# Gate arithmetic moved ahead of the scans, and a tail spread over the score banks

## What was changed

Five edits. On VectorE the gates of the next batch are computed between the last reciprocal of the forget gate and the scans, not behind the factors. On ScalarE the exponential that they need stands ahead of the last three attention exponentials of the cycle, not behind them. On ScalarE the hidden state is first copied from the PSUM banks to h_tok, and its squares are then taken from h_tok. In the tail the transposes of rank 1 go into the first scores' bank pair and two of the four last value products into the second's. In the tail VectorE, not GpSimd, adds the two ranks, and TensorE's order is changed to fit.

```diff
@@ -321,12 +321,8 @@
                 cycle(B - 2, p, B - 1, None, None)
             for p in range(PAIRS):
                 cycle(B - 1, p, None, None, None)
-            summed(LAST - 4, PAIRS - 5, B - 1)
             scaled(LAST, PAIRS - 1, 0)
-            summed(LAST - 3, PAIRS - 4, B - 1)
             scaled(LAST, PAIRS - 1, 1)
-            summed(LAST - 2, PAIRS - 3, B - 1)
-            summed(LAST - 1, PAIRS - 2, B - 1)
 
         @block.scalar
         def _(act):
@@ -364,13 +360,13 @@
 
             def hidden_tokens(q, bank=None):
                 act.wait_ge(s["h_ps"], q + 1)
-                for j in range(2):
-                    src = from_halves()[:, :, j, :] if bank is None else tile2(bank[:, j * 128:(j + 1) * 128])
-                    act.activation(tile2(sq[:, j * 128:(j + 1) * 128]), src, ACT.Square,
-                                   accum_out=ssq[:, j:j + 1]).then_inc(s["ssq_ready"], 1)
                 dst = row_halves(h_tok) if bank is None else h_tok[:, :]
                 src = from_halves() if bank is None else bank[:, 0:T]
                 act.activation(dst, src, ACT.Copy).then_inc(s["htok_ready"], 1)
+                act.wait_ge(s["htok_ready"], q + 1)
+                for j in range(2):
+                    act.activation(sq[:, j * 128:(j + 1) * 128], h_tok[:, j * 128:(j + 1) * 128], ACT.Square,
+                                   accum_out=ssq[:, j:j + 1]).then_inc(s["ssq_ready"], 1)
 
             def routed_t(q, bank=None):
                 act.wait_ge(s["xn2_ps"], q + 1)
@@ -415,11 +411,11 @@
                                bias=negmax[:, u * 4 + c:u * 4 + c + 1],
                                accum_out=den[:, u * 4 + c:u * 4 + c + 1]).then_inc(s["probs_ready"], 1)
 
-            def to_sbuf(n, p, r):
+            def to_sbuf(n, p, r, src=ps_tt):
 
                 act.wait_ge(s["pT_ps"], 2 * n + r + 1)
                 dst = probT[2 * (p % 2) + r][:, :].rearrange("p (i o q) -> p o i q", o=2, q=64)
-                act.activation(dst, ps_tt[:, :].rearrange("p (o i q) -> p o i q", o=2, q=64),
+                act.activation(dst, src[:, :].rearrange("p (o i q) -> p o i q", o=2, q=64),
                                ACT.Copy).then_inc(s["pT_ready"], 1)
 
             def cycle(b, p, q2, q1, q0):
@@ -449,6 +445,8 @@
                 exp(n, p, 1, 0)
                 if exists(n + 1) and p not in K_ON_DVE:
                     k_evac(n + 1, (p + 1) % PAIRS)
+                if q2 is not None and p == 4:
+                    gate_exp(q2)
                 for c in range(1, 4):
                     exp(n, p, 1, c)
 
@@ -456,8 +454,6 @@
                     forget_input(q1)
                 if q1 is not None and p == 2:
                     output_z(q1)
-                if q2 is not None and p == 4:
-                    gate_exp(q2)
                 if q0 is not None and p == 6:
                     forget_input(q0)
 
@@ -498,7 +494,7 @@
                 cycle(B - 1, p, None, None, None)
             for n in (LAST - 2, LAST - 1, LAST):
                 for r in range(2):
-                    to_sbuf(n, n % PAIRS, r)
+                    to_sbuf(n, n % PAIRS, r, ps_s[0] if r == 1 else ps_tt)
 
         @block.vector
         def _(dve):
@@ -706,11 +702,11 @@
                 g4 = gate[:, bass.ds(4 * b, 4)].rearrange("p (r o t) -> p r o t", r=2, o=1).to_broadcast([128, 2, 2, 2])
                 dve.tensor_tensor(f4, f4, g4, ALU.mult).then_inc(s["fac_ready"], 1)
 
-            def masked(n, b):
+            def masked(n, b, bank=ps_v):
                 dve.wait_ge(s["pv_ps"], n + 1)
                 if not (isinstance(n, int) and n == 0):
                     dve.wait_ge(s["osum_ready"], n)
-                dve.tensor_tensor(o_m[:, :], ps_v[:, :], seq(mask, b, 2 * T), ALU.mult).then_inc(s["om_ready"], 1)
+                dve.tensor_tensor(o_m[:, :], bank[:, :], seq(mask, b, 2 * T), ALU.mult).then_inc(s["om_ready"], 1)
 
             def finished(b):
                 dve.wait_ge(s["out_ps"], b + 1)
@@ -760,6 +756,9 @@
                     choose(q2)
                 if q1 is not None and p == 4:
                     forget_chunk(q1, 3)
+                if q2 is not None and p == 4:
+                    gates(q2)
+                if q1 is not None and p == 4:
                     scans(q1)
                     stabilized(q1)
                     denominators(q1)
@@ -771,8 +770,6 @@
                     factors(n - 1, (p - 1) % PAIRS, b if p >= 1 else b - 1)
                 if q0 is not None and p == 2:
                     moments_in(q0)
-                if q2 is not None and p == 4:
-                    gates(q2)
                 if q1 is not None and p == 4:
                     denominator_chunk(q1, 0)
                     denominator_chunk(q1, 1)
@@ -849,12 +846,21 @@
                 cycle(B - 2, p, B - 1, None, None)
             for p in range(PAIRS):
                 cycle(B - 1, p, None, None, None)
+            def summed(n, p):
+                dve.wait_ge(s["om_ready"], n + 1)
+                dve.tensor_tensor(o_sum[:, p * T:(p + 1) * T], o_m[:, 0:T], o_m[:, T:2 * T],
+                                  ALU.add).then_inc(s["osum_ready"], 1)
+
             masked(LAST - 4, B - 1)
             factors(LAST, PAIRS - 1, B - 1)
+            summed(LAST - 4, PAIRS - 5)
             masked(LAST - 3, B - 1)
-            masked(LAST - 2, B - 1)
+            summed(LAST - 3, PAIRS - 4)
+            masked(LAST - 2, B - 1, ps_s[1][:, 0:512])
+            summed(LAST - 2, PAIRS - 3)
             masked(LAST - 1, B - 1)
-            masked(LAST, B - 1)
+            summed(LAST - 1, PAIRS - 2)
+            masked(LAST, B - 1, ps_s[1][:, 512:1024])
             finished(B - 1)
 
         @block.tensor
@@ -1003,17 +1009,17 @@
                 if r == 1 or exists(n - 1):
                     pe.wait_ge(s["pT_ready"], 2 * n + r)
 
-            def to_keys(n, p, r):
+            def to_keys(n, p, r, banks=ps_t):
 
                 for i in range(8):
                     h, c, j = i // 4, i // 2 % 2, i % 2
                     for o in HALVES:
-                        last = pe.transpose(ps_t[o // 64][:, i * 64:(i + 1) * 64],
+                        last = pe.transpose(banks[o // 64][:, i * 64:(i + 1) * 64],
                                             prob[2 * (p % 4) + r][o:o + 64, h * 512 + j * T + c * 128:h * 512 + j * T + (c + 1) * 128],
                                             ident[o:o + 64, o:o + 64])
                 last.then_inc(s["pT_ps"], 1)
 
-            def values(n, p, v_done):
+            def values(n, p, v_done, bank=ps_v):
 
                 pe.wait_ge(s["v_ready"], v_done)
                 for r in range(2):
@@ -1022,7 +1028,7 @@
                         if r == 1 and c == 1 and exists(n + 4):
                             keys_wait(n + 2, 0)
                         for h in range(2):
-                            last = pe.matmul(ps_v[64 * h:64 * h + 64, r * T:(r + 1) * T],
+                            last = pe.matmul(bank[64 * h:64 * h + 64, r * T:(r + 1) * T],
                                              v_m[p][:, c * 128 + 64 * h:c * 128 + 64 * h + 64],
                                              probT[2 * (p % 2) + r][:, h * 512 + c * T:h * 512 + (c + 1) * T],
                                              start=(c == 0), stop=(c == 1))
@@ -1118,7 +1124,7 @@
                 if final:
 
                     project_gates(b)
-                    project_pairs(b, range(PAIRS - 5))
+                    project_pairs(b, range(PAIRS - 6))
                 if exists(n - 4):
                     if final:
                         ps_v_emptied(n)
@@ -1180,29 +1186,37 @@
                 cycle(B - 2, p, B - 1, None, None)
             for p in range(PAIRS):
                 cycle(B - 1, p, None, None, None)
-            to_keys(LAST - 2, PAIRS - 3, 0)
+
+            rank1 = (ps_s[0][:, 0:512], ps_s[0][:, 512:1024])
+
+            def keys(n, r):
+                pe.wait_ge(s["scaled_ready"], 4 * n + 2 * r + 2)
+                if n > LAST - 2:
+                    pe.wait_ge(s["pT_ready"], 2 * (n - 1) + r + 1)
+                elif r == 0:
+                    pe.wait_ge(s["pT_ready"], 2 * (n - 1) + 2)
+                else:
+                    pe.wait_ge(s["probs_ready"], 4 * (2 * LAST + 1))
+                to_keys(n, n % PAIRS, r, rank1 if r == 1 else ps_t)
+
+            keys(LAST - 2, 0)
+            keys(LAST - 2, 1)
+            project_pairs(B - 1, range(PAIRS - 6, PAIRS - 5))
             pe.wait_ge(s["om_ready"], LAST - 3)
             values(LAST - 3, PAIRS - 4, LAST + 1)
-            keys_wait(LAST - 2, 1)
-            to_keys(LAST - 2, PAIRS - 3, 1)
+            keys(LAST - 1, 0)
+            keys(LAST - 1, 1)
             project_pairs(B - 1, range(PAIRS - 5, PAIRS - 4))
-            keys_wait(LAST - 1, 0)
-            to_keys(LAST - 1, PAIRS - 2, 0)
+            pe.wait_ge(s["probs_ready"], 4 * (2 * LAST + 2))
```

(16 more changed lines are left out.)

## The program it belongs to

```python
# recurrence, per batch
i_gate = softcap(i_pre + input_bias); f_gate = -softplus(f_pre)
m_next = maximum(f_t + m, i_t)
i_s = exp(i_t - m_next); f_s = exp(f_t + m - m_next)
c = f_s * c + i_s * tanh(z_t); n = f_s * n + i_s
h = sigmoid(o_t) * (c / (n + EPS_N))
out = h / sqrt(mean(h * h) + EPS_RMS) * scale          # x = x + out
# router: hidden layer, layer norm, relu, logits
tp, ti = top_k(softmax(logits), 2); tp = tp / tp.sum(-1, keepdims=True)
gates = (one_hot(ti, 8) * tp[..., None]).sum(-2)
# each expert: 16 heads of 8
p = softmax(q @ k.T * scale); o = p @ v
acc = acc + (o @ ow.T + ob) * g[..., None]             # x = x + acc
```

## Baseline

| | |
|---|---|
| time, median of 3 runs | 1081.76 us (1080.79 to 1082.24) |
| the profiled execution's own time | 1082.55 us |
| its span in the profile | 1080.5 us, mean granted TensorE clock 0.95 |
| busy | TensorE 966.6 us, VectorE 893.9, ScalarE 825.2, GpSimd 697.5 |
| TensorE's score matmuls (L995) idle before them | 65.5 us, of it 51.3 until VectorE's write of xs (L717) |
| TensorE's value projections (L872 v_w) idle before them | 13.3 us, of it 10.0 until ScalarE's h_tok (L373) |
| tail, 1059.98 to 1077.53 us | TensorE's pieces in the timeline add up to 15.7 us of 17.55 |

### Profiler output for the unedited kernel

One profiled execution on the slowest core, in us unless ns is written; L12 is line 12 of the kernel. 1 busy time (PEld: TensorE's weight loads), 2 busy tenths in 40 slices (PEclk: granted clock), 3 DMA queues, 4 the chain that ended last, 5 costly groups with the idle time before them and its releaser, 6 DMA issues.

```text
span 1080.5 us, 33543 instructions
## 1 busy us (share of the span) xinstructions
PE 966.6 (89%) x12222; PEld 724.4 (67%) x12222; DVE 893.9 (83%) x2195; ACT 825.2 (76%) x2646; POOL 697.5 (65%) x850
## 2 busy tenths in 40 slices
PE   3678989899898998989899898998989899899997
PEld 2456766677666776767677676776766677677775
DVE  6688888989888888888989888888888988887762
ACT  2377969689696977969689696977969689697974
POOL 2156757667575775757668575775757667576765
PEclk8598999999899998989999898999989999999999
DMA  6000000000000000000000000000000000000000
GB/s 193 1 2 2 2 7 0 5 0 0 5 0 5 0 0 5 0 5 0 5 0 0 5 0 5 0 0 5 0 5 0 5 1 2 7 2 7 2 6 7
DMA packets 9503, 7.94 MB, mean 7 GB/s; under 512 B 1896, under 2 KB 8176, under 8 KB 9456
## 3 DMA queue, kind: packets, MB, share of 16 engines
q1 hardware_dynamic: 9024, 7.04, 2.1%
q10 hardware_dynamic: 432, 0.26, 0.1%
HBM read 5.20 MB, written 2.10 MB: 7 GB/s over the span
## 4 chain that ended last, share of the span: by engine, by line
PE 63%; DVE 18%; ACT 12%; issue 5%; POOL 1%; DMA 0%; DVEq 0%; POOLq 0%; ACTq 0%
PE ps_mv L872 20%; PE ps_s L995 17%; PE ps_mv L1025 15%; PE ps_t L1011 10%; ACT prob L414 6%; ACT probT L422 3%; DVE negmax L694 3%; DVE g_e L660 3%; DVE rdn L563 1%; DVE q_m L676 1%; DVE run_m L547 1%; DVE o_m L713 1%; DVE goh L647 1%; DVE gate L657 1%; DVE run_n L548 1%
## 5 line engine op out<-in xcount | busy, mean ns | idle before, releaser
L260 POOL TENSOR_TENSOR prob<-prob,fac 128x512 f32<-128x512 f32 x512 | 518.8, 1044 | 286.7 <-DVE fac L707 286.6
L414 ACT ACTIVATE prob<-ps_s,negmax 128x256 f32<-128x256 f32 x1024 | 479.0, 489 | 129.4 <-DVE negmax L694 129.4
L694 DVE TENSOR_REDUCE negmax<-ps_s 128x2 f32<-128x512 f32 x512 | 330.5, 683 | 39.2 <-PE ps_s L995 37.8
L995 PE MATMUL ps_s<-k_m,q_m 64*128 64x256 f32 x2048 | 282.0, 402 | 65.5 <-DVE xs L717 51.3
L422 ACT ACTIVATE probT<-ps_t 128x1024 f32<-128x1024 f32 x256 | 266.8, 1042 | 66.8 <-PE ps_t L1011 65.5
L995 PEld LDWEIGHTS ps_s<-k_m,q_m 64*128 64x128 f32 x2048 | 182.6, 191 | 119.6 <-issue 82.4
L1025 PE MATMUL ps_mv<-probT,v_m 128*64 128x256 f32 x2048 | 245.4, 382 | 0.2 <-DVE o_m L713 0.2
L414 ACT ACTIVATION_READ_ACCUMULATOR prob<-ps_s,negmax 128x1 f32 x1024 | 227.2, 222 | 0.0
L1025 PEld LDWEIGHTS ps_mv<-probT,v_m 128*64 128x64 f32 x2048 | 150.0, 139 | 76.7 <-issue 7.1
L1011 PEld LDWEIGHTS ps_t<-ident,prob 64*128 64x128 f32 x4096 | 159.8, 141 | 49.3 <-issue 44.3
L1011 PE MATMUL ps_t<-ident,prob 64*128 64x64 f32 x4096 | 182.2, 228 | 1.9 <-ACT probT L422 1.9
(11 more groups left out here) (126 smaller groups left out, 829.2 us busy)
## 6 DMA issues: line engine op xcount, KB each, us to landing
out<-xs SPq DMA_DIRECT2D x16, 128.0 KB, 1.8
xs<-in_x SPq DMA_DIRECT2D x1, 640.0 KB, 9.5
q_w<-in_qW SPq DMA_DIRECT2D x1, 512.0 KB, 4.9
k_w<-in_kW SPq DMA_DIRECT2D x1, 512.0 KB, 5.8
v_w<-in_vW SPq DMA_DIRECT2D x1, 512.0 KB, 6.5
v_b<-in_vb SPq DMA_DIRECT2D x1, 512.0 KB, 7.4
o_w<-in_oW SPq DMA_DIRECT2D x1, 512.0 KB, 7.9
w_gates<-in_W ACTq DMA_DIRECT2D x1, 256.0 KB, 3.3
```

The lines of the kernel that those rows point to most:

```text
L260: pool.tensor_tensor(pr, pr, bc(fac[:, u * 4 + 2 * h:u * 4 + 2 * h + 2], T), ALU.mult).then_inc(s["scaled_ready"], 1)
L414: act.activation(prob[u][:, c * T:(c + 1) * T], ps_s[r][:, c * T:(c + 1) * T], ACT.Exp, bias=negmax[:, u * 4 + c:u * 4 + c + 1], accum_out ...
L694: dve.tensor_reduce(negmax[:, u * 4 + 2 * h:u * 4 + 2 * h + 2], ps_s[r][:, h * 512:(h + 1) * 512].rearrange("p (c k) -> p c k", c=2), AX.X ...
L995: last = pe.matmul(ps_s[r][:, h * 512 + j * T:h * 512 + (j + 1) * T], q_m[p % 2][64 * h:64 * h + 64, r * T + j * 128:r * T + (j + 1) * 128 ...
```

## On the chip

Run time went down by 1.4%.

The changed kernel takes 1066.95 us (median of 4, 1064.72 to 1068.4) against 1082.0 us (1080.79 to 1082.53): a ratio of 0.9858, 95% interval 0.9842 to 0.9873. It is faster by 15 us; 48 were forecast, and 1066.95 lies above the range. The profiled execution took 1067.42 us, its span is 1065.5 us, the mean granted clock 0.957 (0.95 before). TensorE's work is unchanged (966.9 us busy), VectorE's fell from 893.9 to 855.4.

The account below looks back on a forecast made before the run. TensorE was taken as the limit over the run (966.6 of 1080.5 us busy), VectorE where the change acts. Gates 35, clock 12 and tail 1 us summed to 48 us: 1034 us, range 1015 to 1054.

Parts of the forecast that it names:

- the wait that the prediction saw: Between pairs 4 and 5 of each batch, TensorE idles 4.01 us until VectorE has written the previous batch's output.
- its six steps of 0.31 us: VectorE's gates ahead of scans and factors, with GpSimd idle: about 1.7 us in place of 4.2.
- 2.5 us per batch gone from VectorE: Faster gates on VectorE were to save 2.5 us per batch, 35 us over 14 batches.
- the clock, 12 us forecast: TensorE in pair 5: an idle of 1.5 us keeps the clock, up to 31 us back, 12 counted.
- The copy to h_tok ahead of the squares, forecast as zero: Pair 0: TensorE freed about 0.4 us earlier, but ScalarE is the chain and gains a wait: zero.
- the tail, 1 us forecast: In the tail, the added banks and VectorE's sums were to give 1 us.
- 15.7 us of work in 17.55: In the tail, TensorE was said to work 15.7 of 17.55 us already, the ground for the small gain there.
- The rival that I named: VectorE's gates are slow by themselves in the new place, the factors come 4.2 us later: 1090 us; slower given 0.04.
- Its other half: With later factors, GpSimd's scaled probabilities miss their transposes by 0.5 us per batch; ScalarE waits for the score differences.

## Looking back

### Why the prediction was wrong

**Main cause of the outcome.** The change took away the wait that the prediction saw, and TensorE ran into another one 1.3 us of its own work later, which the prediction had not looked for: ScalarE may not write the next gate rows before GpSimd has copied the old ones, and GpSimd does that behind its four scaled products. With that copy alone moved ahead (behind the first product) the changed kernel takes 1015.37 us instead of 1066.95. With the gates' move alone, the kernel before takes 1079.16 us against 1080.65, no measurable difference. With the early copy, but the gates back behind the factors, the changed kernel takes 1072.23 us. So neither move does it by itself.

**Right: what bounds the batch, and why the gates are slow.** The prediction had TensorE waiting once per batch for VectorE's write of the previous batch's output, and the gates in front of it slow because GpSimd works beside them. That wait was 51.3 us in total and is 13.7, which is 37.6 us against 35 forecast. The gate products take 175 ns in place of 965, and the whole gate arithmetic 1.36 us; the prediction had 1.7 (its six steps of 0.31 us would make 1.9). The products are as fast behind VectorE's scans, as long as they stand ahead of the factors that start GpSimd (1069.77 us in all), so it is GpSimd's products beside them that made them slow.

**Wrong, and the step that failed: that 2.5 us per batch gone from VectorE are 2.5 us gone from the batch, 35 us over the run.** I looked for what releases TensorE at one point and did not ask what releases it next. The copy of g_cur hangs on the factors, which now come behind the gates: counted from VectorE's evacuation of v_m in pair 4, the factors went from 6.12 to 7.41 us, TensorE's release from 12.48 to 9.63, and GpSimd's copy only from 12.59 to 12.32. Before, it ended 1.25 us ahead of ScalarE's write of the gate rows; now that write waits 1.88 us for it. TensorE's value projection waits with it, 30.3 us in 14 batches. The release is 2.85 us earlier, and the stretch from it to the next pair's scores is 11.14 us in place of 8.57. What is left is 0.3 us, and a batch in the middle of the run takes 64.9 us in place of 65.0.

**Wrong: the clock, 12 us forecast.** The prediction said that an idle of 1.5 us would keep TensorE's clock, worth 2.2 us per batch or up to 31 us, and counted 12 of them. In the changed kernel the idle is split in two (1.14 and 2.29 us), and in most batches the clock still falls: 0.61 over the 6.5 us behind it, the projections at 2.83 us in the chain instead of 1.52. TensorE's busy time, in which a lower clock shows, is 966.9 us against 966.6. The size was right, though. With the second idle at 0.29 us the granted clock is 1.00 in that stretch, and 51.6 us come back: in a batch in the middle of the run (60.36 us in place of 64.87) 2.0 us of idle and 2.5 of clock. That run, at 1015.37 us, is at the low end of the range given; the range would have held a kernel without the second wait.

**Wrong: the copy to h_tok ahead of the squares, forecast as zero.** With the squares first again the changed kernel takes 1073.98 us, 7.0 more. It acts by the clock: batches in the middle take 64.9 us either way, but of the fourteen batches with the second idle three have a granted clock of 1.00 in the 7 us around its end in the changed kernel and four 0.76; with the squares first none has 1.00 and three have 0.71 to 0.76. Where the clock stays up, from the second batch on, the same edit changes 1015.37 to 1014.6 us, and the copy first costs 0.17 us per batch. So the reasoning (ScalarE is the chain in pair 0) held, and an effect came from elsewhere. What in the order of two short operations, 40 us ahead of the idle, decides over the clock stays open.

**Mis-sized: the tail, 1 us forecast.** Between the kernel before with the gates moved (1079.16) and the changed kernel with the squares first (1073.98) only the tail differs: 5.2 us, in the traces 4.6 behind the last copy of g_cur. I had added up pieces of the timeline that overlap and got 15.7 us of work in 17.55. TensorE was in fact busy 14.84 us there, which left 2.7 us to gain, and its value products stood at 1.75 to 1.95 us in the chain, where those that follow without a gap have 1.73. From the last scores to the end of the write TensorE was idle 3.7 of 25.04 us; after the change it is idle 0.55 of 20.42.

So the 13.7 us from 1080.65 to 1066.95 are made up of 1.5 (gates, within noise), 5.2 (tail) and 7.0 (order of the squares, by the clock). The last term is the least certain, since the changed kernel ran at another time than the others: between the profiled spans it is 6.2 us, and by the ratios to the kernel before the three are 0.5, 4.8 and 10.0 us, 15.3 in all.

The rival that I named, gates slow by themselves, is refuted by the 175 ns. Its other half, that later factors (1.3 us later, not 4.2) make GpSimd late, was the right direction with the wrong victim: not the probabilities' transposes but the copy of the gate rows.

### What to carry to other kernels

When a long wait of the bounding engine is to go, list the waits behind it up to the next stage, and take the slack of each from the timeline: a copy that ended 1.25 us early is the next limit once the engine comes 3 us earlier. Put short operations with two SBUF inputs where GpSimd is idle, and let a small copy on which a ring of buffers hangs go ahead of the long products. Judge small edits in a kernel that falls to the lower clock once per batch only together with the clock of the batches: the copy ahead of the squares gained 7.0 us there and cost 0.17 us per batch where the clock stayed up.

### What the runs showed of the hardware

- The same idle does not always cost clock. In the changed kernel an idle of about 2.3 us behind one of about 1.1 stands in fourteen of sixteen batches, and in the 7 us from GpSimd's copy of g_cur on (the second idle ends 0.9 us into them) the granted clock was 0.54 to 0.59 in seven of the fourteen, 0.76 in four and 1.00 in three (62.4 us for such a batch in the middle against 64.9). The page "TensorE: Matmul & The Clock Gate" of the Trainium skill (Part 1, What's actually happening) has two states, half and full rate, by how busy the engine has been; the means between 0.5 and 1.00 fit a change of level inside the window.
- A gate product of 175 ns beside a GpSimd product is stretched to nearly the other's length, 965 ns against 1044. With the gates behind the factors and GpSimd's copy of 400 ns beside the first of two gate products, the two took 1.32 us together in place of 1.97, which fits one of about 0.32 us that ends with the copy (598.49 against 598.46 us) and one of 0.97.
- The clock was the larger part of what the second wait cost in a batch in the middle of the run, 2.5 of 4.5 us. Over the whole run it was the smaller, since the clock did not fall in every batch: without that wait TensorE was busy 22.7 us less and idle 29.8 us less.
